# First attention layer with weights and values in float32r high and low parts, and the next layer's first sums begun in its tail

### Which function is being tuned?

```python
def _L0_gnn_ref(inputs, graph, W, b_lin, b):
    h = jnp.einsum('bnc,cd->bnd', inputs, W) + b_lin
    scores = jnp.einsum('bnd,bmd->bnm', h, h) * graph[None, :, :]
    scores = jnp.where(scores == 0.0, NEG, scores)
    attention = jax.nn.softmax(scores, axis=2)
    return jnp.einsum('bnm,bmd->bnd', attention, h) + b

def _L1_gnn_ref(features, A, W1, b1, g1, be1, W2, b2, g2, be2):
    A_norm = A + jnp.eye(n, dtype=A.dtype)
    ...
    A_hat = A_norm * dinv[:, None] * dinv[None, :]
    agg = jnp.einsum('nm,bmd->bnd', A_hat, features)
    ...

x = _layernorm(x + _L0_gnn_ref(x, adj, ...), axis=-1)
x = _layernorm(x + _L1_gnn_ref(x, adj, ...), axis=-1)
x = _layernorm(x + _L2_gnn_ref(x, L2_gnn_W, adj, L2_gnn_bias), axis=-1)
x = _layernorm(x + _L3_gnn_ref(x, adj, L3_gnn_W, L3_gnn_a), axis=-1)
```

### What was edited?

The transposed weights are kept as a float32 copy (P32) and split on GpSimd into a high part rounded to float32r and a low part that is the rest. For tile 7 of each batch ScalarE writes the high part itself from PSUM. The values are split likewise: ScalarE writes the high part, VectorE the low. The output of two tiles at a time (256 columns) is the sum of three float32r products, high by high, high by low and low by high; half of a pair's 24 products go into each step, ahead of that step's scores. ScalarE now makes the negated row maximum, and VectorE's mask goes into the tile itself and no longer into a buffer of its own. The output copies on ScalarE are four of 256 columns for a batch and no longer two of 512. At the end of the layer the neighbour sums of batch 0 of the second layer stand between the last two pairs of products, and what they need is made up to a batch earlier. The diff, cut to its core:

```diff
-        REG = {0: attention_regions(8, 12, C, 20, 36, 44, 16, 76, 80), 3: attention_regions(56, 60, WS, 68.25, 16, 0, 24, 40, 44)}
+        Hf = H[:].rearrange("p a t n -> p (a t n)")
+        def split_region(kb, size_kb):
+            return Hf[:, int((kb + 16) * 256):int((kb + 16 + size_kb) * 256)]
+        hT32 = region(48, 4)
+        hsplit = [agHL[:].rearrange("p a (t c) -> p a t c", c=C),
+                  split_region(8, 8).rearrange("p (a t c) -> p a t c", a=2, c=C)]
+        PS = split_region(16, 32).rearrange("p (g a m n) -> p g a m n", g=2, a=2, m=NT)
+        T0 = region(52, 16).rearrange("p (q n) -> p q n", q=4)
+        P32 = region(68, 8).rearrange("p (q m n) -> p q m n", q=2, m=NT)
+        OT0 = region(76, 4).rearrange("p (q n) -> p q n", q=2)
+        Y0 = region(80, 4).rearrange("p (q t c) -> p q t c", q=2, c=C)
+        REG = {3: attention_regions(56, 60, WS, 68.25, 16, 0, 24, 40, 44)}
...
-            def body(k):
+            def h_back(half):
+                for t in range(half * HT, half * HT + HT):
+                    mm = nc.tensor.transpose(psB[:, t % HT * P:(t % HT + 1) * P], hT32[:, t * P:(t + 1) * P], ident[:])
+                mm.then_inc(A["hn_ps"], 1)
+            def back(b, h):
...
+                pe.wait_ge(A["ot_done"], b * 4 + 2 * h + 2)
+                for t in range(HT):
+                    tr = nc.tensor.transpose(psB[:, t * P:(t + 1) * P], OT0[:, h, t * P:(t + 1) * P], ident[:])
+                tr.then_inc(A["back_done"], 1)
...
-                    if k.index == B and r == 1:
+                    if k.index == B and r == 0:
                         pe.wait_ge(dinv_ok, 1)
+                        pe.wait_ge(A["w_done"], B * NT - 1)
...
+                    if k.cur and r >= 4 or k.prev and r <= 3:
+                        u = (r - 4) % NT
+                        pair, part = u // 2, u % 2
+                        bb, q = (b, p) if r >= 4 else (b - 1, 1 - p)
+                        o = psO[:, pair % 2 * 2 * P:(pair % 2 + 1) * 2 * P]
+                        if part == 0:
+                            pe.wait_ge(A["split_ok"], bb * NT + 2 * pair + 2)
+                            if pair or k.prev:
+                                pe.wait_ge(A["ot_done"], bb * 4 + pair)
+                            if pair == 0:
+                                pe.wait_ge(A["hn_ok"], b * 2 + 2)
+                        high, low = hsplit[q][:, 0], hsplit[q][:, 1]
+                        for m in range(part * HT, part * HT + HT):
+                            ph, pl = PS[:, pair % 2, 0, m, :], PS[:, pair % 2, 1, m, :]
+                            nc.tensor.matmul(o, high[:, m, :], ph, start=(m == 0), stop=False)
+                            nc.tensor.matmul(o, high[:, m, :], pl, start=False, stop=False)
+                            mm = nc.tensor.matmul(o, low[:, m, :], ph, start=False, stop=(m == NT - 1))
+                        if part:
+                            mm.then_inc(A["pv_done"], 1)
...
-                    if (k.prev and r <= 4) or (k.cur and r >= 5):
-                        j = (r - 1) % 4
-                        if j == 0:
-                            half_no = b * 2 + (r - 1) // 4 - 1
...
-                        q = p if r >= 5 else 1 - p
-                        hq = (((r - 1) // 4) - 1) % 2
-                        for m in (2 * j, 2 * j + 1):
-                            mm = nc.tensor.matmul(psO[:], hN[:, q, m, 0:C], PT[:, hq, m, :],
-                                                  start=(m == 0), stop=(m == NT - 1))
-                        if j == 3:
-                            mm.then_inc(A["pv_done"], 1)
...
+                    if k.prev and r == 0:
...
+                            pe.wait_ge(A["y0_ok"], b * 2 - 2)
+                        back(b - 1, 0)
+                    if k.prev and r == 4:
...
+                            pe.wait_ge(A["y0_ok"], b * 2 - 1)
+                        back(b - 1, 1)
+                    if k.index == 0 and r <= 1:
+                        if r:
+                            pe.wait_ge(A["hn_ok"], 1)
+                        else:
+                            pe.wait_ge(h32_ok, 2)
+                        h_back(r)
                     if not k.nxt:
                         continue
...
-                    if r in (6, 7):
+                    if r in (5, 6) and k.index != -1:
                         pe.wait_ge(h32_ok, b * 2 + 4)
-                        if r == 7:
+                        if r == 6:
                             pe.wait_ge(A["hn_ok"], b * 2 + 3)
                         elif k.prev:
                             pe.wait_ge(A["y0_ok"], b * 2)
-                        for t in range(HT):
-                            tt = (r - 6) * HT + t
-                            mm = nc.tensor.transpose(psB[:, t * P:(t + 1) * P], xT[:, tt * P:(tt + 1) * P], ident[:])
-                        mm.then_inc(A["hn_ps"], 1)
+                        h_back(r - 5)
...
+                    values(b + 1, 1 - p, r - 5)
+            def values(b, q, half):
+                act.wait_ge(A["hn_ps"], b * 2 + 1 + half)
+                nc.scalar.activation(hsplit[q][:, 0, half * HT:(half + 1) * HT, :], v4(psB[:]), ACT.Copy,
+                                     scale=1.0 / DOWN).then_inc(A["hn_hi"], 1)
+            def pair(b, i):
+                act.wait_ge(A["pv_done"], b * 4 + i + 1)
+                nc.scalar.copy(OT0[:, i // 2, i % 2 * 2 * P:(i % 2 + 1) * 2 * P],
+                               psO[:, i % 2 * 2 * P:(i % 2 + 1) * 2 * P]).then_inc(A["ot_done"], 1)
...
+                    if k.cur and r in (5, 7):
+                        pair(b, (r - 5) // 2)
+                    if k.prev and r in (1, 3):
+                        pair(b - 1, 2 + r // 2)
                     if r >= 1 and k.nxt:
                         aux(b, p, r - 1, k.cur)
-                    if r == 0 and k.cur and k.prev:
-                        aux(b - 1, 1 - p, NT - 1, True)
+                    if k.index == 0 and r in (1, 2):
+                        values(0, 0, r - 1)
...
-                        j = (r - 1) % 4
-                        hq = ((r - 1) // 4) % 2
-                        if j == 0 and k.prev:
-                            act.wait_ge(A["pv_done"], b * 2 + (r - 1) // 4 - 1)
+                        t = (r - 1) % NT
+                        cols_n = slice(t % 2 * P, (t % 2 + 1) * P)
+                        if k.prev or r >= 3:
+                            act.wait_ge(A["split_ok"], s - 2)
+                        if t in HIGH_ON_ACT and (k.prev or t >= 4):
+                            act.wait_ge(A["pv_done"], (b if r else b - 1) * 4 + t // 2 - 1)
                         for half in range(2):
+                            ms = slice(half * HT, (half + 1) * HT)
                             act.wait_ge(A["tr_done"], s * 2 - 1 + half)
-                            nc.scalar.copy(PT[:, hq, half * HT:(half + 1) * HT, j * P:(j + 1) * P],
-                                           v4(psT[half][:])).then_inc(A["pt_done"], 1)
+                            if t in HIGH_ON_ACT:
+                                nc.scalar.copy(PS[:, t // 2 % 2, 0, ms, cols_n], v4(psT[half][:]))
+                            nc.scalar.copy(P32[:, t % 2, ms, :], v4(psT[half][:])).then_inc(A["pt_done"], 1)
                     if k.cur:
                         i = p * NT + r
+                        act.wait_ge(A["w_done"], b * NT + r + 1)
+                        alone(act)
+                        nc.scalar.activation(negmax[:, i:i + 1], rowmax[:, i:i + 1], ACT.Copy,
+                                             scale=-1.0).then_inc(A["nm_ok"], 1)
                         act.wait_ge(A["nm_ok"], b * NT + r + 1)
-                        nc.scalar.activation(T[:, r % 4, :], T[:, r % 4, :], ACT.Exp, bias=negmax[:, i:i + 1],
+                        nc.scalar.activation(T0[:, r % 4, :], T0[:, r % 4, :], ACT.Exp, bias=negmax[:, i:i + 1],
...
-                    if k.prev and r in (0, 4):
-                        h = 1 if r else 0
-                        half_no = b * 2 - 2 + h
-                        act.wait_ge(A["pv_done"], half_no + 1)
-                        nc.scalar.copy(OT[:, h, :], psO[:]).then_inc(A["ot_done"], 1)
...
-                    if k.index == B and r == 0:
+                    if k.index == B - 1 and r == 5:
...
+            def values(b, q, half):
+                ts = slice(half * HT, (half + 1) * HT)
+                dve.wait_ge(A["hn_hi"], b * 2 + 1 + half)
+                nc.vector.scalar_tensor_tensor(hsplit[q][:, 1, ts, :], v4(psB[:]), 1.0 / DOWN,
+                                               hsplit[q][:, 0, ts, :].bitcast(F32), ALU.mult,
+                                               ALU.subtract).then_inc(A["hn_ok"], 1)
...
-                        nc.vector.scalar_tensor_tensor(U[:, r % 2, :], psS[r % 2][:], 0.0, G[:, r, :], EQ,
-                                                       ALU.max).then_inc(A["zero_done"], 1)
```

(131 more changed lines are left out.)

36 lines of the change are left out of this document (11 added, 25 removed).

### What does the profiler show before the change?

The page is one execution under the profiler, slowest core; times in us unless marked ns, Lnnn a source line. Parts: engine busy times, 40 slices in busy tenths (PEclk is TensorE's granted clock), DMA queues, the critical chain, the costliest instruction groups (busy, mean ns, idle before and its releaser), DMA issues.

```text
span 824.6 us, 13469 instructions
## 1 busy us (share of the span) xinstructions
PE 759.5 (92%) x3686; PEld 568.5 (69%) x3686; DVE 614.2 (74%) x1584; ACT 560.3 (68%) x1221; POOL 288.9 (35%) x427
## 2 busy tenths in 40 slices
PE   6899999999999999999989899998789989999885
PEld 4666676666666658887446587587677877887774
DVE  2677776878778865777678877637888888888884
ACT  6877686766868665665918823811798787788773
POOL 0110000000000000001014722733788888888882
PEclk9999999999999999999989999999799999999998
DMA  8432010110000000000000000100011011100001
GB/s 312 182 120 59 2 52 0 51 52 25 0 0 0 1 1 0 0 0 1 0 1 0 1 1 0 52 27 0 2 39 40 14 51 38 39 24 13 25 14 39
DMA packets 22970, 26.39 MB, mean 32 GB/s; under 512 B 1168, under 2 KB 18832, under 8 KB 22928
## 3 DMA queue, kind: packets, MB, share of 16 engines
q1 hardware_dynamic: 22928, 25.90, 9.3%
HBM read 17.50 MB, written 4.19 MB: 26 GB/s over the span
## 4 chain that ended last, share of the span: by engine, by line
PE 24%; POOL 14%; DVE 12%; issue 8%; ACT 5%; POOLq 0%; DVEq 0%; ACTq 0%
PE psS L1068 7%; POOL arena L1014 7%; PE psS L1153 5%; PE psS L1099 3%; POOL arena L970 3%; POOL arena L1007 2%; ACT H L1258 2%; DVE arena L761 2%; DVE stats L549 2%; POOL small L1017 1%; ACT arena L1260 1%; PE psO L645 1%; PE psT L596 1%; PE psT L1078 1%; POOL negmax L1021 1%
## 5 line engine op out<-in xcount | busy, mean ns | idle before, releaser
L645 PE MATMUL psO<-arena 128*128 128x256 f32 x496 | 121.3, 389 | 0.0
L323 PE MATMUL psO<-arena 128*128 128x512 f32 x256 | 120.2, 593 | 0.0
L430 ACT COPY arena<-psT 128x512 f32<-128x512 f32 x128 | 68.9, 591 | 60.5 <-PE psT L307 60.5
L676 ACT ACTIVATE arena<-arena,negmax 128x1024 f32<-128x1024 f32 x64 | 74.2, 1160 | 52.3 <-DVE arena L767 51.1
L1014 POOL TENSOR_SCALAR arena<-arena 128x1024 f32<-128x1024 f32 x64 | 91.4, 1428 | 45.5 <-DVE small L761 45.5
L936 POOL TENSOR_SCALAR negmax<-rowmax 128x1 f32<-128x1 f32 x64 | 12.3, 193 | 263.3 <-DVE rowmax L507 263.3
L645 PEld LDWEIGHTS psO<-arena 128*128 128x128 f32 x496 | 92.3, 196 | 10.6
L501 DVE SCALAR_TENSOR_TENSOR arena<-psS,G 128x1024 f32<-128x1024 f32 x64 | 77.8, 1216 | 22.8 <-PE psS L274 22.1
L596 PE MATMUL psT<-ident,arena 128*128 128x128 f32 x512 | 70.9, 283 | 22.5 <-ACT arena L728 21.1
L507 DVE CUSTOM_DVE_ANT_0 arena<-psS,arena 128x1024 f32<-128x1024 f32 x64 | 78.4, 1225 | 11.2 <-DVE arena L501 8.7
L767 DVE SCALAR_TENSOR_TENSOR arena<-arena 128x1024 f32<-128x1024 f32 x64 | 82.5, 1290 | 5.5 <-POOL arena L1014 5.5
(11 more groups left out here) (188 smaller groups left out, 1467.8 us busy)
## 6 DMA issues: line engine op xcount, KB each, us to landing
arena<-xt_dram SPq DMA_DIRECT2D x8, 512.0 KB, 3.9
X<-adj_dram SPq DMA_DIRECT2D x4, 1024.0 KB, 10.0
X<-adjt_dram SPq DMA_DIRECT2D x4, 1024.0 KB, 11.9
X<-x_dram SPq DMA_DIRECT2D x8, 512.0 KB, 4.3
arena<-X SPq DMA_DIRECT2D x8, 512.0 KB, 2.9
out_dram<-arena SPq DMA_DIRECT2D x16, 256.0 KB, 2.3
wl2S<-wl_dram SPq DMA_DIRECT2D x1, 192.0 KB, 9.2
w1tS<-w1t_dram SPq DMA_DIRECT2D x1, 128.0 KB, 11.0
```

The lines of the kernel that those rows point to most:

```text
L323: mm = nc.tensor.matmul(psO[:], hN[:, q, m, 0:C], PT[:, hq, m, :], start=(m == 0), stop=(m == NT - 1))
L645: mm = nc.tensor.matmul(o, hN[:, q, m, 0:C], PT[:, pair // 2, m, pair % 2 * 2 * P:(pair % 2 + 1) * 2 * P], start=(m == 0), stop=(m == NT - 1))
```

### How long did it take before?

| | before |
|---|---|
| median of 3 runs | 824.87 us (824.61 to 825.67) |
| the profiled execution, own time | 826.37 us |
| its span | 824.6 us |
| mean granted TensorE clock | 0.978 |
| TensorE busy, whole span | 759.5 us, 92% |
| VectorE, ScalarE, GpSimd busy, whole span | 614.2, 560.3, 288.9 us |
| from 100 to 200 us: TensorE, VectorE, ScalarE, GpSimd busy | 100.00, 76.35, 76.28, 4.38 us |
| from 320 to 360 us: the same | 40.00, 27.82, 24.69, 0.00 us |

### What was expected?

TensorE was taken to bound the first layer. Savings of 24 us of its work and 2 us at the layer's end, less 16 us of waits and 3 us in batch 0, gave about 7 us saved: 818 us, range 804 to 830.

### Did it help?

The edit cost 3.8% of the run time.

The change makes the kernel slower: 856.76 us (median of 4, 856.06 to 857.97) against 825.25 us (median of 4), a ratio of 1.0384 with a 95% interval of 1.0369 to 1.0400, so 31.5 us more.

What follows compares the result with a forecast made beforehand.

Steps and rivals of the forecast that it cites:

- the sum: Whole kernel: 24 + 2 - 16 - 3, about 7 us saved, giving 818 us.
- GpSimd's own time, about 4 us a tile: First layer, each tile: 1.43 us high part, 2.37 us low part, with handoffs some 4.0 us, against a 3.6 us step.
- VectorE's busy share of 76%: First layer, 100 to 200 us: VectorE and ScalarE stand at 76% while TensorE is busy throughout.
- 24 us of TensorE work saved: First layer's products: twelve at 0.116 us, 1.39 us a step, replace 1.77 us; 0.38 us less for 64 tiles.
- TensorE waits about 2 us a batch for the split's result: Pair's odd tile, transposes to products: 4.0 to 4.5 us available, copies and split need about 5; 16 us in all.
- ScalarE as the bound: First layer: ScalarE, near 31 us of a batch of about 35, becomes the bound; about 831 us; slower overall 0.22.
- The tail: First layer's end: starting the neighbour sums inside its last waits fills about 2 us more.

### Why was the prediction wrong?

The prediction was 818 us, 7 us faster; measured were 856.76 us, 31.5 us slower.

**The main cause, which the sum did not have.** While GpSimd runs one of its two wide split operations, VectorE's operations that read two tiles from SBUF wait until GpSimd's instruction ends: a product of two 128x4 tiles took 2.09 us where it takes 0.16, and the low part of the next batch's h 1.85 us in the mean where it took 0.75. Put as a dead load, whose results nothing reads, on the kernel before, with its old products and the negation on ScalarE, the two GpSimd operations a tile cost 30.6 us (857.61 against 827.01 us), nearly the whole measured loss of 31.5 us. Cut to one column each in the kernel after, they give back 33.2 us (823.58 us). With the full split kept and VectorE's exposed operations given an operand in PSUM the kernel took 837.34 us, 19.4 us less. This is the step that failed: the prediction counted the split only as GpSimd's own time, about 4 us a tile, and as a result that TensorE waits for, 16 us in all, and put its effect on VectorE at nothing.

The Trainium skill states this, in "SBUF — State Buffer", section "SBUF: two separate sides": VectorE and GpSimd share a pair of ports as an exclusive lock, taken for a whole instruction, which concerns VectorE operations with two SBUF inputs or in a two-port mode. The traces agree for two SBUF inputs (2.33 us for four elements a partition beside a GpSimd subtraction of 2.38 us). A one-input float32 multiply-add on four elements was held as well (1.02 us beside a GpSimd operation of 1.04 us); which mode it ran in no trace shows. The statistics, with one SBUF input, were not held (0.30 us at most), nor were operations with an operand in PSUM (the row maximum took 1224 to 1227 ns in all kernels).

**How it reached the time.** VectorE went from 107.8 us busy in 140.9 us (four batches) to 132.8 us in 150.8 us. VectorE's busy share of 76% was read as room; the waiting and the 1.4 us a batch for the values' low part used it. Late output rows of VectorE then made TensorE wait 12.5 us in six places between 55 and 283 us, about 2.1 us each. Behind four of the six its granted clock was 0.50 (1.2 GHz) for about 3 us; behind the other two, as long, it stayed at 1.00. The split lengthened four batches by 16.7 us (150.8 us against 134.1). For 9.9 us of this TensorE was idle, and 6.9 us are longer busy time for the same matmuls, an estimated 5 us of it by the half clock. The half clock adds to the loss so, as a consequence. It is not needed for it: the kernel with the dead load had clock 1.00 from 132 to 282 us and took 149.5 us for the four batches.

**24 us of TensorE work saved: about twice too much.** The column rate was right (0.12 us for a product of 256 columns), but the twelve take 1.51 us with the step's start, not 1.39. The four old records were worth 1.71 us of the step (3.97 us less 1.39 us for scores and 0.87 us for transposes), not 1.77, and the whole step went from 3.97 to 3.77 us. That is 0.2 us for each of 64 tiles, 13 us. Without the split, steady batches fell by 1.7 us, but batch 0 was 2.5 us and the last batch 3.3 us longer, and the start 2.8 us later, with a zeroing that only this run has. So nothing was left of it at the last tile's maximum (291.3 us in both kernels).

**TensorE waits about 2 us a batch for the split's result: the wrong wait.** In the kernel after, TensorE's products waited for GpSimd's low part for 2.4 us in five places between 55 and 283 us, about 0.4 us a batch. It waited for VectorE. With the full split and VectorE's exposed operations given an operand in PSUM, it waited 0.2 us in all for GpSimd from 55 to 270 us.

**ScalarE as the bound, named as the strongest way to a slower kernel: not it.** The negations alone on the kernel before cost 1.2 us. Without the split ScalarE had 112.9 us busy in the four batches of 134.1 us, 28 us a batch and not 31, and TensorE was idle for 0.6 us of them. The kernel did come out on the slower side, but by another mechanism.

**The tail.** The 2 us to be gained by starting the neighbour sums inside the layer's last waits are there without the split: with the last maximum at the same time as in the kernel before, TensorE was 3.6 us ahead in the second layer's sums, and the whole kernel 2.3 us faster. But the term left out what was moved to feed them. The low part of the scaled batch 0 now stood in front of the last tile and took 5.85 us under the split. With it put back behind that tile the kernel took 852.44 us, 4.3 us less.

**Open.** With the exposed operations in PSUM the kernel was still 13.8 us slower than without the split. Of this, 9.1 us stand in the six batches behind batch 0 (213.6 us against 204.4; 213.0 in the kernel before). Waits of that run for the next scores, the one-input operations still held, and an effect of the split's length that shows in no wait for GpSimd may share this; no run parts them.

### What carries over to other kernels?

Before work goes to an idle GpSimd, list VectorE's operations that read two tiles from SBUF, and its multiply-adds on one, the tiny ones too: each can wait for a whole GpSimd instruction, and its price is who waits for it, not its size. Where GpSimd's time falls in the step matters: two wide one-operand instructions, 2.3 us a tile, fell beside VectorE's reads of PSUM and cost 1 us in all; with a two-operand one as the second, 3.6 us a tile, the cost was 30.6 us. In a profile, look for a small VectorE operation with a mean far above its minimum.

### What did the runs show of the hardware?

- VectorE's waiting for GpSimd appears as the duration of its operation, not as idle time: 0.16 us became 2.35 us at most, and GpSimd's own length stayed at 2.39 us.
- A one-operand GpSimd operation (1.04 us) holds VectorE too, and a one-operand multiply-add of VectorE on float32 in SBUF is held too (128x4, 1.02 us).
- Not every read of SBUF is held. Beside the same GpSimd instructions the layer norm's statistics on one SBUF tile took 0.30 us at most, and the operation for the output rows, with a tile in PSUM, one in SBUF and a column of one value a partition in SBUF, 0.35 us at most.
- A float32r product of 128x256 starts every 0.12 us, half of the 0.23 us for 512 columns, each with its own weight load; the first of a step costs about 0.1 us more.
- After an idle stretch of TensorE of 2.08 us, with 1.00 before it, the granted clock was 0.50 for 3 us and then rose again. This came behind four of six such stretches in one run; behind the other two, of 2.10 us, it stayed at 1.00.
